# A mixture-of-experts layer on eight cores: the first sparse block's weights from f32, additions behind the gathers

### What is the reference?

```python
x = x + attention(layernorm(x), w_aq, w_ak, w_av, w_ao)      # w_a*: 1024 x 8 heads x 128
xf = layernorm(x).reshape(-1, 1024)
shared = (silu(xf @ sw1) * (xf @ sw3)) @ sw2                  # 1024 -> 2048 -> 1024
logits = xf @ router_w.T + experts_bias
rw, sel = top_k(logits, 2)
cw = (one_hot(sel, 8) * softmax(rw)[..., None]).sum(axis=1)
g = einsum('td,edh->teh', xf, w1)
u = einsum('td,edh->teh', xf, w3)
moe = einsum('te,teh,ehd->td', cw, silu(g) * u, w2)
out = x + moe + shared
```

### What was edited?

Expert 0 gets at least one block, so that the first sparse block is always its own. That block's w13 is loaded by four plain DMAs with a cast from f32 and its w2 by eight, in the places of the gathers. Only experts 1 to 7 are cast to bf16 in DRAM (28 copies), and the copies' loop starts four numbers later. In the sparse blocks the addition of block n-1 is issued behind all gathers of block n. The wait on the casting copies moves from ahead of the first gather into the first sparse block.

```diff
--- before.py
+++ after.py
@@ -85,7 +85,7 @@
     zf_d = inp("c_zf", [128, DM], F32)
     zb_d = inp("c_zb", [128, DM], BF16)
     out_d = nc.dram_tensor("out", [T + 128, DM], F32, kind="ExternalOutput").ap()
-    w13b_d = nc.dram_tensor("w13b", [NE * 2 * 128, 16384], BF16).ap()
+    w13b_d = nc.dram_tensor("w13b", [(NE - 1) * 2 * 128, 16384], BF16).ap()
     xn2_d = nc.dram_tensor("xn2", [T + 128, DM], BF16).ap()
     tb_d = nc.dram_tensor("tb", [NB * 128, 2], I32).ap()
 
@@ -254,8 +254,8 @@
     xt_act = sem("xt_act")
 
     RT_SEL = 15
-    RT_SLOT = 36
-    RT_IDX = 53
+    RT_SLOT = 37
+    RT_IDX = 54
 
     def steps(h):
         s = 0
@@ -335,7 +335,7 @@
         e.tensor_scalar_mul(nm, mxs[:, 4:5], -1.02 / DH).then_inc(ng_pl, 1)
 
     def pool_precast(e, i):
-        e.dma_start(out=w13b_d[i * 64:(i + 1) * 64, :], in_=w13_d[i * 64:(i + 1) * 64, :],
+        e.dma_start(out=w13b_d[(i - 4) * 64:(i - 3) * 64, :], in_=w13_d[i * 64:(i + 1) * 64, :],
                     max_dma_last_dim=8192).then_inc(precast, 16)
 
     def pool_acc(e, lim, n):
@@ -362,6 +362,11 @@
                              in_offset=bass.IndirectOffsetOnAxis(ap=idx13[:, 2 * b + k:2 * b + k + 1], axis=0),
                              bounds_check=lim, oob_is_err=False).then_inc(l13[k], 16)
 
+    def pool_w2first(e, j):
+        e.wait_ge(w2f_pe, 8 * (NSH - 1) + j + 1)
+        e.dma_start(out=w2_s[:, j * 2048:(j + 1) * 2048],
+                    in_=w2_d[j * 128:(j + 1) * 128, :]).then_inc(l2[j], 16)
+
     def pool_g2(e, lim, b, j):
         e.wait_ge(w2f_pe, 8 * (NSH + b - 1) + j + 1)
         e.indirect_dma_start(out=w2_s[:, j * 2048:(j + 1) * 2048], out_offset=None, in_=w2_d[0:NE * 1024, :],
@@ -378,7 +383,7 @@
     def pool_prog(e):
         limt = e.to_reg(T + 127)
         lims = e.to_reg(NB * 128 - 1)
-        lim13 = e.to_reg(NE * 256 - 1)
+        lim13 = e.to_reg((NE - 1) * 256 - 1)
         lim2 = e.to_reg(NE * 1024 - 1)
         e.dma_start(out=wvo[:, :], in_=wv_d, max_dma_last_dim=8192).then_inc(ld_w[0], 16)
         e.dma_start(out=wq_s, in_=wq_d, max_dma_last_dim=8192).then_inc(ld_w[1], 16)
@@ -387,7 +392,7 @@
         e.dma_start(out=rwT[:, :], in_=rw_d).then_inc(ld_tab, 16)
         e.memset(va[:, :, :, 128:129], 1.0).then_inc(vone, 1)
         e.wait_ge(ld_c, 32)
-        npc = 0
+        npc = 4
         for g in range(NTT):
             pool_ln(e, g)
             if g in (7, 11, 15):
@@ -443,28 +448,41 @@
                 pool_xg(e, limt, 0)
                 pool_xg(e, limt, 1)
             if n == NSH - 1:
-                e.wait_ge(rt, RT_IDX)
-                e.wait_ge(precast, 16 * NE * 4)
-                pool_g13(e, lim13, 0, 0)
-                pool_g13(e, lim13, 0, 1)
+                for c in range(4):
+                    e.wait_ge(a_pe, 4 * n + c + 1)
+                    e.dma_start(out=w13[:, c * 8192:(c + 1) * 8192],
+                                in_=w13_d[(c // 2) * 128:(c // 2 + 1) * 128, (c % 2) * 8192:(c % 2 + 1) * 8192],
+                                max_dma_last_dim=8192).then_inc(l13[c // 2], 16)
         for n in range(NSH, NBLK):
             b = n - NSH
             e.wait_ge(a_pe, 4 * n + 1)
-            if b > 0:
+            if b == 1:
+                pool_w2first(e, 6)
+                pool_w2first(e, 7)
+            if b > 1:
                 pool_g2(e, lim2, b - 1, 6)
                 pool_g2(e, lim2, b - 1, 7)
+            if b == 0:
+                e.wait_ge(rt, RT_IDX)
+                e.wait_ge(precast, 16 * 28)
             if b + 1 < NB:
                 pool_g13(e, lim13, b + 1, 0)
             for j in range(3):
-                pool_g2(e, lim2, b, j)
-            pool_acc(e, limt, n - 1)
+                if b == 0:
+                    pool_w2first(e, j)
+                else:
+                    pool_g2(e, lim2, b, j)
             e.wait_ge(a_pe, 4 * n + 3)
             if b + 2 < NB:
                 pool_xg(e, limt, b + 2)
             for j in range(3, 6):
-                pool_g2(e, lim2, b, j)
+                if b == 0:
+                    pool_w2first(e, j)
+                else:
+                    pool_g2(e, lim2, b, j)
             if b + 1 < NB:
                 pool_g13(e, lim13, b + 1, 1)
+            pool_acc(e, limt, n - 1)
         pool_g2(e, lim2, NB - 1, 6)
         pool_g2(e, lim2, NB - 1, 7)
         pool_acc(e, limt, NBLK - 1)
@@ -581,7 +599,7 @@
             xs = xn2T[n % XR]
         else:
             b = n - NSH
-            e.wait_ge(l13[c // 2], 16 * (b + 1))
+            e.wait_ge(l13[c // 2], 16 * (b + 2))
             e.wait_ge(xt_act, b + 1)
             xs = xgT[b % 2]
         for kc in range(KC):
@@ -889,9 +907,11 @@
                         thr.rearrange("p (o j) -> p o j", o=1).broadcast_to([128, 8, 16]), ALU.is_gt).then_inc(rt, 1)
         e.wait_ge(rt, k + 6)
         e.tensor_reduce(nb, r_c[:, :].rearrange("p (x j) -> p x j", j=16), AX.X, ALU.add).then_inc(rt, 1)
+        e.wait_ge(rt, k + 7)
+        e.tensor_scalar_max(nb[:, 0:1], nb[:, 0:1], 1.0).then_inc(rt, 1)
 
     def dve_route_cum(e):
-        k = RT_SEL + 7
+        k = RT_SEL + 8
         for sh, src, dst in ((1, nb, ca), (2, ca, cb8), (4, cb8, ca)):
             e.wait_ge(rt, k)
             e.tensor_copy(dst[:, 0:sh], src[:, 0:sh]).then_inc(rt, 1)
@@ -899,7 +919,7 @@
             k += 2
 
     def dve_route_slot(e):
-        k = RT_SEL + 13
+        k = RT_SEL + 14
         sl2 = slot_i[:, :].rearrange("p (t k) -> p t k", k=2)
         e.wait_ge(rt, k)
         e.tensor_sub(cb8, ca, nb).then_inc(rt, 1)
@@ -934,9 +954,9 @@
         e.memset(sk[:, 0:1], 0.0).then_inc(rt, 1)
         e.tensor_tensor(sk[:, 1:NB], ea[:, 1:NB], ea[:, 0:NB - 1], ALU.is_equal).then_inc(rt, 1)
         k += 2
-        for idx, pc, w in ((idx13, pcol13, 2), (idx2, pcol2, 8)):
+        for idx, pc, w, off in ((idx13, pcol13, 2, -256.0), (idx2, pcol2, 8, 0.0)):
             e.wait_ge(rt, k)
-            e.tensor_scalar_mul(eb2, ea, 128.0 * w).then_inc(rt, 1)
+            e.tensor_scalar(eb2, ea, 128.0 * w, off, ALU.mult, ALU.add).then_inc(rt, 1)
             e.wait_ge(rt, k + 1)
             e.scalar_tensor_tensor(eb2, sk, float(SKIP), eb2, ALU.mult, ALU.add).then_inc(rt, 1)
             e.wait_ge(rt, k + 2)
```

### Where does the old version spend its time?

The page is one execution under the profiler, slowest core; times in us unless marked ns, Lnnn a source line. Parts: engine busy times, 40 slices in busy tenths (PEclk is TensorE's granted clock), DMA queues, the critical chain, the costliest instruction groups (busy, mean ns, idle before and its releaser), DMA issues.

```text
span 1971.6 us, 30247 instructions; the slowest of 8 cores (1918.2 to 1971.6 us)
## 1 busy us (share of the span) xinstructions
PE 1705.4 (87%) x9704; PEld 826.4 (42%) x9704; DVE 497.3 (25%) x1012; ACT 507.5 (26%) x784; POOL 766.5 (39%) x827
## 2 busy tenths in 40 slices
PE   4878888886589999887799899898989899898996
PEld 2434444443234444433344444344444444343443
DVE  3334343332123332311112112121212112121111
ACT  3536666664112221100111111111111111111110
POOL 2255554441001110232145455354545455454553
PEclk9989999998789999998899999899999999999998
DMA  9999999999999999997662945748284854848112
GB/s 201 182 132 123 112 111 111 112 112 148 196 165 159 162 186 124 117 76 58 190 130 33 246 76 139 171 123 198 46 237 84 230 89 118 190 106 215 34 33 33
DMA packets 105954, 261.47 MB, mean 133 GB/s; under 512 B 55904, under 2 KB 56032, under 8 KB 103728
## 3 DMA queue, kind: packets, MB, share of 16 engines
q0 software_dynamic: 90912, 229.10, 70.0%
q1 hardware_dynamic: 14896, 30.45, 5.5%
HBM read 860.68 MB, written 109.39 MB: 492 GB/s over the span
## 4 chain that ended last, share of the span: by engine, by line
PE 54%; DMA 23%; issue 7%; another core or an unknown queue 6%; DVE 3%; ACT 3%; POOL 3%; DVEq 0%; POOLq 0%; SPq 0%; ACTq 0%
PE ps L590 13%; PE ps L589 12%; PE ps L617 12%; DMA w2v<-w,wvo 8%; DMA out<-xr 7%; DMA w13s<-w13b,wvo 5%; PE ps L485 4%; PE ps L528 3%; ACT al L1058 2%; PE ps L513 2%; PE ps L600 2%; DMA ot<-x 2%; PE ps L659 1%; POOL w2v L367 1%
## 5 line engine op out<-in xcount | busy, mean ns | idle before, releaser
L589 PE MATMUL ps<-w13s,xr 128*128 128x512 bf16 x1248 | 475.8, 381 | 24.2 <-DMA w13s<-w13b,wvo 17.9
L590 PE MATMUL ps<-w13s,xr 128*128 128x512 bf16 x1248 | 474.6, 380 | 1.2 <-issue 1.2
L617 PE MATMUL ps<-w2v,al 128*128 128x512 bf16 x1760 | 407.7, 389 | 78.0 <-DMA w2v<-w,wvo 48.7
L367 POOL DMA_INDIRECT w2v<-w,wvo x312 | 311.5, 998 | 184.2 <-issue 68.1
L812 DVE TENSOR_TENSOR al<-ps,al 128x512 bf16<-128x512 f32 x220 | 152.1, 691 | 684.5 <-ACT al L1066 586.1
L1066 ACT ACTIVATE al<-ps 128x512 bf16<-128x512 f32 x220 | 131.3, 597 | 748.7 <-PE ps L590 572.2
L617 PEld LDWEIGHTS ps<-w2v,al 128*128 128x128 bf16 x1760 | 170.5, 99 | 304.0 <-issue 117.3
L589 PE MATMUL ps<-w13s,al 128*128 128x512 bf16 x512 | 201.4, 393 | 23.4 <-DMA w13s<-w 23.4
L1058 ACT ACTIVATE al<-ps,negm 128x512 bf16<-128x512 f32 (+1 forms) x320 | 188.5, 622 | 71.6 <-PE ps L513 29.5
L590 PE MATMUL ps<-w13s,al 128*128 128x512 bf16 x512 | 200.8, 392 | 0.0
L589 PEld LDWEIGHTS ps<-w13s,xr 128*128 128x128 bf16 x1248 | 122.8, 98 | 155.2 <-issue 28.4
(11 more groups left out here) (122 smaller groups left out, 1396.0 us busy)
## 6 DMA issues: line engine op xcount, KB each, us to landing
w13b<-w POOLq DMA_DIRECT2D x32, 2048.0 KB
ot<-x SPq DMA_DIRECT2D x16, 512.0 KB, 30.9
xr<-x SPq DMA_DIRECT2D x16, 512.0 KB, 14.3
w13s<-w POOLq DMA_DIRECT2D x4, 2048.0 KB, 72.9
out<-xr SPq DMA_DIRECT2D x16, 512.0 KB, 15.5
out<-al POOLq DMA_DIRECT2D x16, 512.0 KB
w2v<-w,wvo POOLq DMA_INDIRECT x312
w2v<-w POOLq DMA_DIRECT2D x8, 512.0 KB, 79.3
```

The lines of the kernel that those rows point to most:

```text
L367: e.indirect_dma_start(out=w2_s[:, j * 2048:(j + 1) * 2048], out_offset=None, in_=w2_d[0:NE * 1024, :], in_offset=bass.IndirectOffsetOnAxi ...
L589: e.matmul(ps[cc % 2], xs[:, kc * 128:(kc + 1) * 128], w13[:, w:w + 512], start=kc == 0, stop=kc == KC - 1)
L590: mm = e.matmul(ps[4 + cc % 2], xs[:, kc * 128:(kc + 1) * 128], w13[:, w + 512:w + 1024], start=kc == 0, stop=kc == KC - 1)
L617: mm = e.matmul(ps[6 + hf], eoT[n % 2][:, hc * 128:(hc + 1) * 128], w2_s[:, w:w + 512], start=hc == 0, stop=hc == 15)
```

### How fast was the old version?

| what | before |
| --- | --- |
| median of 3 runs | 1963.01 us |
| profiled execution, its own time | 1973.16 us |
| its span, slowest core (core 5) | 1971.6 us |
| spans of the 8 cores | 1918.2 to 1971.6 us |
| TensorE matmul busy | 1705.4 us (87%) |
| GpSimd busy | 766.5 us (39%) |
| casting copies w13b<-w | 32 of 2048 KB each |
| gathers of w13 / of w2 issued | 78 / 312 |
| chain that ended last | TensorE 54%, DMA 23% |

### What did the forecast say?

TensorE was taken to bound the kernel after about 950 us, with the change acting where it does not. 1963 + 27 - 12 - 15 = 1963 us, less 2 us for the first addition: 1961 us, range 1928 to 1992 us.

### What happened to the run time?

Change in run time: +5.4%.

The changed kernel took 2072.1 us, the median of 4 runs (2051.83 to 2179.68), beside 1978.29 us for the kernel before in the same comparison. The ratio is 1.0536 with a 95% interval of 1.0406 to 1.0667: slower by about 5%.

What follows compares the result with a forecast made beforehand.

Steps and rivals of the forecast that it cites:

- a loss of 27 us at the first sparse block: First sparse block: f32 weights loaded with a cast land at 112 to 160 GB/s, ending its w2 product 15 to 45 us later.
- a gain of 12 us from fewer casts: Between 800 and 900 us: four of 32 casts fewer let queues run dry earlier, returning 12 of 23 us TensorE idle.
- a gain of 15 us from the new order of the additions: Seven expert switches: no 0.5 MB addition ahead of w2 chunks 3 to 5, perhaps 15 of 48.7 us w2 waits go.
- a harm: Expert switches: the first addition may wait behind half of w13 and hold the last two w2 chunks; 2 us taken off.
- the waits for an unknown queue: Between 800 and 900 us: ScalarE and VectorE waits, 11.86 us the longest, behind most of TensorE's 23 us idle.

### Why the prediction missed

The forecast was no change, 1961 us in a range of 1928 to 1992 us, from a loss of 27 us at the first sparse block, a gain of 12 us from fewer casts and a gain of 15 us from the new order of the additions. The kernel became 5% slower, 1.0536 times the kernel before (1.0406 to 1.0667).

**The step that failed: the additions' new place was counted as a gain of 15 us.** The argument was that an addition of 0.5 MB no longer runs in front of w2 chunks 3 to 5. It had not been asked whether the DMA queue was busy at the time when the addition ran. Without the addition it wasn't: while a new expert's weights are fetched into single buffers, the queue twice waits for TensorE to free the next piece, and the additions ran in these gaps for nothing. With the additions behind the gathers the gaps stay empty (in 4 us between the halves of w13, on one core, the DMA engines' busy share is 0.38 where it was 0.91) and the additions run later, in the stretch that TensorE waits for. This is the main cause of the slowdown: the two blocks at each new expert took 62.1 us together, 54.9 us before, and seven experts make 50 us of it. The order change alone, in the kernel before, made it 1.0274 times as long (1.016 to 1.0388), with 61.9 us for the two blocks; with the additions put back in the changed kernel they took 56.2 us, and 1.0148 times the time of the kernel before remained. With each addition cut to half its rows, the two blocks fell from 61.9 to 58.0 us behind the gathers, and in the old place they stayed at 55.5 us and the time at 0.9959 of the kernel before (0.9915 to 1.0003).

The Trainium skill, in "DMA: Bandwidth & Descriptors" under "Two DMAs through the same engine are not ordered", says that descriptors in one queue of a DMA engine start in order. The traces agree: an addition issued 1.9 us ahead of the gather of half of w13 moved that half's first packet from 16.3 to 19.8 us after the first half's.

The prediction did name a harm, that the first addition of an expert may wait behind half of w13 and hold the last two w2 chunks, but priced it at 2 us in all, where about 7 us were paid at each expert, and took the 2 us off the sum (1963 to 1961 us), though a harm adds to it. Even that picture was not right: with the addition moved ahead of that half, but behind the w2 gathers, the kernel still took 1.0294 times as long as before (1.0205 to 1.0384).

**The first block's direct load: right in kind and in size.** It was to put the end of the block 27 us later (15 to 45), since f32 with a cast would land 112 to 160 GB/s. In the chain the first half of w13 was waited for 31.24 us in place of 18.19 us, and half of w13, 4.2 MB, in that time is 134 GB/s. From the first issue of the load to the block's result it took 87.4 us in the median of the cores, 63.7 us before: 24 us more. (Counted from the copy of the last but one shared result, since the direct load is issued a little sooner behind it, it is 89.5 us in place of 69.1 us: 20 us more.) The result itself came only 11.5 us later (1015.5 us, 1004.0 us before), because the load was issued earlier, at 926.7 in place of 939.9 us. With this part of the change alone, on another chip, the load was issued at 944.0 us and the result came at 1030.8 us, and the ratio was 1.0148 (1.0048 to 1.0247), which is 29 us of some 1973 us at its middle and 9 to 49 us at its ends: in line with the 24 us measured and the 27 us forecast.

**Fewer casts: not the gain that was forecast.** 12 us were to come back from the waits for an unknown queue between 800 and 900 us. The transfers did end earlier, DMA share 0.27 in place of 0.97, and such waits still stand in the chain, 6.61 and 6.50 us. In both kernels only some of the cores have them: on core 0 before and on core 5 after the shared blocks go by at 22 us each in this stretch. In the changed kernel with the additions back in their old place cores 0 to 3 were busy for only 81 to 88 of these 100 us, at a DMA share of 0.19 to 0.33, while in the kernel before they were busy for 99 to 100 us at a share of 1.03 to 1.05. So these waits are not made by the casts; what makes them stays open. They also move the first block's load: its issue stood at 926.7 and 944.0 us in the two kernels with 28 casts, and at 927.9 to 952.9 us in the five with 32, in the median of the cores. What does go with the change is a smaller thing: from the copy of the last but one shared result to the first issue of the load it was 2.1 us on every core with the direct load, and 2.8 to 10.4 us before. That part was not taken apart.

**What is left.** The pairs and the later first result add up to 50 + 11.5 = 61.5 us, beside 1998.4 - 1941.2 = 57 us between the medians of the spans. The slowest core grew by 78.7 us. There TensorE's signals that ScalarE sees late, told below, come on top: blocks away from a new expert took 23.6 us on cores 1 and 3, 22.1 us on cores 4 to 7 (medians). The kernel before had such a core too (23.2 us on core 5), so that the change is what makes them longer is not shown.

### What carries over to other kernels?

A transfer that looks as if it stood in front of the critical ones may be free, because the queue is waiting for a buffer at that moment: look at the DMA share in windows of a few microseconds before moving it. With single-buffered weights, put the unavoidable small transfers into the gap between a piece's last use and the next release, as soon as their data is ready, and not behind the gathers. A load that saves a copy beforehand pays only if the copy held up more than the load costs; here the direct load cost 24 us, and the four copies less gave back no 12 us that a run shows.

### What did the runs show of the hardware?

**Late signals on some cores.** Four cores of the changed kernel and five of the kernel before start ScalarE's activation 0.15 us after the last w13 matmul of each chunk, in the median of the sparse blocks. In the changed kernel, cores 1 and 3 show 2.4 to 2.5 us instead at chunk 0 of a block, and cores 0 and 2 show 0.7 to 0.8 us there and 1.4 to 1.6 us at chunk 1; in the kernel before it was 1.0 to 1.6 us at chunk 0 on cores 4, 5 and 7. With the additions alone moved, behind all gathers or ahead of the second half of w13, cores 0 and 1 show 3.6 to 3.9 us at chunk 0, and their blocks away from a new expert took 25.2 to 26.4 us. ScalarE's timeline of core 3, kernel after:

```profile
1186.51 0.60 ACT L1086 ACTIVATE al<-ps 128x512 bf16<-128x512 f32 x1 [5.41 <-remote]
1187.86 0.60 ACT L1086 ACTIVATE al<-ps 128x512 bf16<-128x512 f32 x1 [0.75 <-PE ps L608]
```

The profile names no releaser within the core for the idle time of 5.41 us. On this core the wait of w2's product for VectorE has come up beside it, 50.9 us in 37 times, while from 1000 us on the kernel before shows 1.2 us of it on cores 0 to 3. The cause stays open: no run isolated it, and it was seen in the kernel before and with either order. So the ratios of single kernels hold some of it, and the times of the two blocks at a new expert are the better measure of the order.

**A gather that moves nothing still waits in the queue.** In the kernel before, on core 5, GpSimd issued a w2 gather of an expert already loaded at 1103.66 us, right behind half of w13 for the next expert; by the chain it landed 13.47 us later, and TensorE's product for the old expert, whose weights were all there, waited for it:

```profile
1103.66 13.47 DMA w2v<-w,wvo
1117.26 3.57 PE ps L617 x8
```

**The granted clock is lower after a wait.** On core 5 of the kernel after, TensorE stood idle from 1094 to 1098 us, and the granted clock in the next window is 0.50, that is 1.2 in place of 2.4 GHz:

```profile
1094.00:1098.00 4.00, 0.00 (x0) 0.00 (x0) 0.00 (x0) 0.00 (x0) 0.00 (x0) 0.97 0.94 245
1098.00:1102.00 4.00, 1.86 (x5) 0.73 (x6) 0.00 (x0) 0.00 (x0) 0.00 (x0) 0.50 1.07 180
1102.00:1106.00 4.00, 4.00 (x23) 2.23 (x21) 1.08 (x2) 1.71 (x2) 0.00 (x0) 0.67 1.06 164
```

The Trainium skill has the same two levels in "TensorE: Matmul & The Clock Gate", under "What's actually happening". The kernel before shows the same on core 5: no matmul from 1112 to 1116 us, and a granted clock of 0.50 from 1116 to 1120 us. The mean granted clock over the span went from 0.962 on the slowest core before to 0.937 after.
